# Block 8 of a fused deformable-convolution kernel: loaded whole into the opening's buffer, first convolution moved ahead of the first tap

## The edit

Block 8's x is loaded whole into `y[:, 0]` during step 7, as in the opening, and the loads through `x_sb` begin with block 9. In step 8 alone TensorE does, ahead of the first tap, the whole remaining first convolution of block 8, the transposes of its pixels and the offset convolution of block 7; the transposes of the offsets stay at the seventh tap index. ScalarE does the two activations of block 8's first convolution and the two pixel copies ahead of its first `corner0`; its copy of the offsets stays ahead of tap index 5. VectorE does the halo copies of block 8 ahead of its first interpolation. No other step changes, and no arithmetic.

```diff
--- before.py
+++ after.py
@@ -248,16 +248,16 @@
 
                 if low == 0:
                     sp.dma_start(y[:, 0], x[0]).then_inc(x_early[0], 16)
-                if low + 1 < LAG_B:
+                if low + 1 <= LAG_B:
                     if low >= 1:
                         sp.wait_ge(conv1_done, 2 * s)
                         sp.sem_inc(sp_waits, 1)
                     sp.dma_start(y[:, 1 - par], x[s + 1]).then_inc(x_early[1 - par], 16)
-                if "A" in on and low >= LAG_B:
+                if "A" in on and low > LAG_B:
                     sp.wait_ge(table_stored, 64 * s)
                     sp.sem_inc(sp_waits, 1)
                     sp.wait_ge(conv1_done, 2 * s)
-                    if low == LAG_B:
+                    if low == LAG_B + 1:
                         sp.wait_ge(weights_split, N_SPLIT)
                     sp.sem_inc(sp_waits, 1)
                     sp.dma_start(x_sb[:], x[s, :, 0:KC // 2, :]).then_inc(x_in, 16)
@@ -405,10 +405,10 @@
                     if ("next A" if ahead else "A") not in on:
                         return
                     b, blow, bpar = s + ahead, low + ahead, (par + ahead) % 2
-                    if blow < LAG_B:
+                    if blow <= LAG_B:
                         pe.wait_ge(x_early[bpar], 16 * (b // 2 + 1))
                     else:
-                        pe.wait_ge(x_in, 32 * (b - LAG_B) + 16 * (half + 1))
+                        pe.wait_ge(x_in, 32 * (b - LAG_B - 1) + 16 * (half + 1))
                     if blow == 0 and half == 0 and m == 0:
                         pe.wait_ge(w1_in, 16)
                     if 1 <= blow <= LAG_B and half == 0:
@@ -420,7 +420,7 @@
                             pe.wait_ge(coord, N_CRD * (b - 2) + CRD_PSUM_READ)
                     for k in chunks:
                         mm = pe.matmul(psA[m][:], w1_sb[:, half * KC // 2 + k, m * P:(m + 1) * P],
-                                       y[:, bpar, half * KC // 2 + k, :] if blow < LAG_B else x_sb[:, k, :],
+                                       y[:, bpar, half * KC // 2 + k, :] if blow <= LAG_B else x_sb[:, k, :],
                                        start=half == k == 0, stop=half == 1 and k == KC // 2 - 1)
                     if half == 1:
                         mm.then_inc(conv1_done, 1)
@@ -619,6 +619,12 @@
                     beside = {0: [lambda: conv1(0, 1), lambda: conv1(1, 0), lambda: conv1(1, 1)] + (
                         ahead[:1] + [turn_mid] + each(offconv, 0, 1) + ahead[1:] + [turn_offs]
                         if low < LAG_B - 1 else [turn_mid] + each(offconv, 0, 1) + [turn_offs] + ahead)}
+                if low == LAG_B:
+
+                    beside = {0: [lambda: conv1(0, 1), lambda: conv1(1, 0), lambda: conv1(1, 1), turn_mid] + each(
+                                  offconv, 0, 1),
+                              7: [turn_offs],
+                              8: [lambda: conv1(0, 0, ahead=1, chunks=[0])]}
                 for k in range(TAPS):
                     for f in beside.get(k, []):
                         f()
@@ -747,6 +753,8 @@
                                       ).then_inc(out_stored[m // 2], 16)
 
                 if low == LAG_B:
+                    for f in each(mid_relu, 0, 1) + each(pixels_copy, 0, 1):
+                        f()
                     corner0(0)
                     corner0(1)
 
@@ -771,6 +779,8 @@
                         8: each(out_relu, 4, 5),
                     }
                     last = each(deformed_relu, 0, 1) + each(out_relu, 6, 7)
+                if low == LAG_B:
+                    before = {5: [offs_copy]}
                 for k in range(TAPS):
                     for f in before.get(k, []):
                         f()
@@ -993,6 +1003,9 @@
                     beside[7] += c1[7] + c2[7] + c3[7] + [positions]
                     beside[8] += c1[8] + c2[8] + each(valT_low, 8) + c3[8] + [coordinates]
                 if low == LAG_B:
+
+                    beside[3].remove(halo_mid)
+                    halo_mid()
                     for c in range(1, 4):
                         interpolate(0, c)
                 for k in range(TAPS):
```

## What the kernel has to compute

```python
# layer 0, per image
out = relu(frozen_bn(conv2d(x, w1)))                 # 1x1, 1024 -> 256
offset = conv2d(out, w_off, pad=1, bias=b_off)       # 3x3, 256 -> 18
out = deform_conv3x3(out, offset, w2)                # 9 taps, each a bilinear gather of 4 corners
out = relu(frozen_bn(out))
x = relu(frozen_bn(conv2d(out, w3)) + x)             # 1x1, 256 -> 1024
# layer 1, grouped by 4, m a coarse 0/1 mask per group
out = relu(gconv(x * m, gw1)) * m                    # 1x1, 1024 -> 256
out = relu(gconv(out, gw2, pad=1)) * m               # 3x3, 256 -> 256
x = relu(gconv(out, gw3) + x)                        # 1x1, 256 -> 1024
```

## The kernel as it stood

| what | before |
|---|---|
| median of 3 runs | 2921.44 us (2916.69 to 2928.83) |
| profiled execution, its own time | 2910.46 us |
| profiled execution, span | 2908.6 us |
| TensorE (PE) busy | 2777.0 us (95%) |
| VectorE (DVE) busy | 2280.3 us (78%) |
| ScalarE (ACT) busy | 1226.3 us (42%) |
| GpSimd (POOL) busy | 1267.6 us (44%) |
| DMA | 864.68 MB, mean 297 GB/s |
| chain that ended last | PE 89%, DVE 5%, issue 3%, DMA 1%, ACT 1%, POOL 1% |

### One profiled run, no edit

The page is one execution under the profiler, slowest core; times in us unless marked ns, Lnnn a source line. Parts: engine busy times, 40 slices in busy tenths (PEclk is TensorE's granted clock), DMA queues, the critical chain, the costliest instruction groups (busy, mean ns, idle before and its releaser), DMA issues.

```text
span 2908.6 us, 46509 instructions
## 1 busy us (share of the span) xinstructions
PE 2777.0 (95%) x12960; PEld 1528.6 (53%) x12960; DVE 2280.3 (78%) x5216; ACT 1226.3 (42%) x2466; POOL 1267.6 (44%) x1159
## 2 busy tenths in 40 slices
PE   7978999999999999999999999999999999999998
PEld 3435555555545545555555555545555555555552
DVE  2138888887878888788887878888888888888871
ACT  1124444444444444344444444444444444444442
POOL 2035544544434534444443444534444455555530
PEclk9989999999999999999999999999999999999999
DMA  8779988888888889888888888989888888888862
GB/s 276 222 272 339 326 285 321 322 324 298 313 297 282 328 297 332 276 299 300 303 324 301 311 295 280 329 297 332 310 311 291 299 320 318 312 298 318 321 235 80
DMA packets 263148, 864.68 MB, mean 297 GB/s; under 512 B 31746, under 2 KB 72834, under 8 KB 254336
## 3 DMA queue, kind: packets, MB, share of 16 engines
q0 software_dynamic: 165888, 604.05, 58.7%
q1 hardware_dynamic: 78592, 190.68, 19.0%
q10 hardware_dynamic: 18432, 67.12, 5.7%
HBM read 747.72 MB, written 114.02 MB: 296 GB/s over the span
## 4 chain that ended last, share of the span: by engine, by line
PE 89%; DVE 5%; issue 3%; DMA 1%; ACT 1%; POOL 1%; DVEq 0%; SPq 0%; ACTq 0%; POOLq 0%
PE psA L422 14%; PE psR L533 14%; PE psD L513 9%; PE psD L514 9%; PE psD L515 9%; PE psR L565 9%; PE psV L494 9%; PE psR L582 4%; PE psR L546 4%; PE psA L461 3%; PE psR L588 3%; DVE val L951 2%; DVE y L934 1%; PE psD L461 1%; PE psA L441 1%
## 5 line engine op out<-in xcount | busy, mean ns | idle before, releaser
L387 POOL DMA_INDIRECT corners<-corner_tables,samples_in x1152 | 1252.6, 1087 | 1541.3 <-DVE val L951 1094.2
L951 DVE SCALAR_TENSOR_TENSOR val<-corners,samples_in,val 128x256 f32<-128x256 f32 x3456 | 1416.4, 477 | 84.1 <-issue 48.3
L715 ACT ACTIVATE valT_hi<-psV 128x512 fp32r<-128x512 f32 x576 | 311.7, 592 | 959.6 <-PE psD L515 763.4
L961 DVE TENSOR_TENSOR valT_lo<-psV,valT_hi 128x512 fp32r<-128x512 f32 x576 | 370.0, 684 | 247.8 <-ACT valT_hi L715 247.5
L701 ACT ACTIVATE val<-corners,samples_in 128x256 f32<-128x256 f32 x1152 | 490.4, 503 | 34.5 <-DMA corners<-corner_tables,samples_in 30.4
L513 PE MATMUL psD<-valT_hi,w_hi 128*128 128x512 f32 x1152 | 484.6, 421 | 0.4 <-DVE valT_lo L961 0.4
L533 PE MATMUL psR<-deformed,w_sb 128*128 128x512 f32 x1024 | 465.0, 596 | 12.5 <-DVE y L882 10.4
L514 PE MATMUL psD<-valT_hi,w_lo 128*128 128x512 f32 x1152 | 456.8, 397 | 0.0
L515 PE MATMUL psD<-valT_lo,w_hi 128*128 128x512 f32 x1152 | 455.8, 396 | 0.0
L422 PE MATMUL psA<-x_sb,w_sb 128*128 128x512 f32 x768 | 372.3, 626 | 33.7 <-DVE scratch L850 7.8
L494 PEld LDWEIGHTS psV<-const_sb,val 128*128 128x128 f32 x2304 | 261.2, 142 | 192.1 <-issue 118.5
(11 more groups left out here) (72 smaller groups left out, 1452.0 us busy)
## 6 DMA issues: line engine op xcount, KB each, us to landing
y<-in_x SPq DMA_DIRECT2D x128, 512.0 KB, 4.0
out<-y ACTq DMA_DIRECT2D x128, 512.0 KB, 3.2
x_sb<-in_x SPq DMA_DIRECT2D x48, 1024.0 KB
corner_tables<-x_sb SPq DMA_DIRECT2D x128, 256.0 KB, 4.9
corners<-corner_tables,samples_in POOLq DMA_INDIRECT x1152, 6.1
y<-in_x SPq DMA_DIRECT2D x8, 2048.0 KB, 10.9
corner_tables<-corners SPq DMA_DIRECT2D x8, 1139.0 KB, 8.6
samples_dram<-samples SPq DMA_DIRECT2D x32, 90.0 KB, 8.3
```

The source lines that it names most:

```text
L387: nc.gpsimd.indirect_dma_start(corners[:, slot, :], None, table, bass.IndirectOffsetOnAxis(ap=index[:, TAPS * t + k:TAPS * t + k + 1], axi ...
L715: nc.scalar.activation(valT_hi[:, m, :], psV[m][:], ACT.Copy).then_inc(valT_ready, 1)
L951: nc.vector.scalar_tensor_tensor(acc, corners[:, n % GS, corner * CMID:(corner + 1) * CMID], samples_in[:, bpar, w:w + 1], acc, ALU.mult, ...
L961: nc.vector.tensor_tensor(valT_lo[:, m, :], psV[m][:], valT_hi[:, m, :].bitcast(F32), ALU.subtract).then_inc(valT_rest, 1)
```

## Timing with the edit

About level: a run takes 0.2% less time than it did.

The kernel got a little faster: 2913.26 us median (2907.32 to 2924.31, 22 runs) against 2919.99 us (2913.62 to 2928.83, 22 runs). The ratio is 0.998, 95% interval 0.9971 to 0.9989, that is 5.8 us, between 3.2 and 8.5 us. The profiled execution of after has a span of 2910.1 us, 1.5 us more than the one of before (2908.6), so the two spans alone show no gain; step 8 has to be read by itself.

A forecast was written before the change was run, and what follows sets the result against it. TensorE was taken to bound the kernel nearly everywhere, but not step 8, paced by VectorE from the third tap. At most 10.5 us gained, minus 5 us for clock falls, gave about 6 us: 2915.0 us, between 2906 and 2925.

The forecast's parts named there:

- TensorE's wait of 7.40 us for x: Step 8, ahead of the second tap: TensorE waits 7.40 us for block 8's x; loading x during step 7 avoids this.
- The convolution's 7.03 us behind the second tap: Step 8: 7.03 us of first convolution behind the second tap's transposes would be gone.
- The second tap's transposes: Step 8 on TensorE: forecast to come at 203.5 us instead of 206.5.
- The first gather: Step 8: forecast to start near 178 us instead of 183.6, the sample load no longer held behind x.
- the offset convolution was to end near 195 us: TensorE ahead of step 8's taps: transposes and offset convolution end near 195 us, after the products near 189.
- Seven taps at 6.1 us, and two at half clock at 2.5 us each: Step 8, to the ninth tap's transposes: VectorE-paced taps reach 246 us; two taps at fallen clock lose 5 us.
- The later steps keep the gain: After step 8: the TensorE-bound steps keep the gain of about 6 us.
- The 32 products at 0.44 us each: TensorE, block 8's first convolution: 32 products run from about 175 us and end near 189.
- The rival of the forecast: Step 8: half clock through all seven taps, 60 us, ninth tap at 264 us, kernel 2929 us; no separate chance given.

## Review

### Why the prediction was right, and where its sum was off

The forecast was 2915.0 us, a gain of some 6 us with "within 0.5%" at 0.88; measured were 2913.26 us and a gain of 5.8 us (3.2 to 8.5).

- **The main cause.** Block 8's x is no longer loaded at the moment at which the first gathers need the DMA queues. Before, 1 MB of x was issued at 177.4 us, 0.5 us ahead of the 90 KB of samples that the gathers wait for, and the first gather began at 183.63 us; after, at 180.36 us. With the whole change and that small load held back to 177.75 us, as late as before but with no x ahead of it, the first gather still began at 180.68 us: the megabyte in front costs 3 us, the later issue 0.3. With the load alone changed, and all orders as before, the first gather began at 178.82 us and step 8 ended 10.7 us earlier than before, and the kernel took 2915.75 us against 2921.16 us (ratio 0.9985, 0.9974 to 0.9996, a gain of 1.2 to 7.6 us; why not all of the 10.7 us of the trace shows there is open). With that same load and the first gather held back to 183.34 us the kernel took 2923.41 us against 2921.65 us (ratio 1.0, 0.9985 to 1.0015), and of the 7.6 us gained up to the second tap's transposes (198.90 us against 206.50) 4.8 us were gone (203.68). Up to there the larger part passes through the start of the gathers. At the end of step 8 6.4 of the 10.7 us were gone, but 2.7 of these lie in a ScalarE wait that the profile doesn't explain. What the rest is made of was not isolated; the second half of x (1 MB at 192.3 us before) no longer lies among the gathers either.
- **TensorE's wait of 7.40 us for x** was named first in the forecast, and it was not what paid: with x early and the gathers late, TensorE waited 15.4 us ahead of the first tap, for corners, where before it had waited 7.40 us for x and then 5.79 us more for corners. A wait of the engine that is the bottleneck elsewhere was here only the first part of a longer wait for something else.
- **The convolution's 7.03 us behind the second tap** were forecast to be gone. They are, and they were paid for in front: ScalarE takes its first corner at 191.43 us instead of 183.38 us with the load alone, and the second tap's transposes come at 203.25 us instead of 198.90. That costs 4.35 us, and the way to the third tap is then 4.05 us shorter (7.89 against 11.94 us). The whole change ended step 8 at 263.80 us, the load alone at 261.36 us, so the new order gave nothing on top. The order alone, without the early load, made the kernel 0.7% slower (0.46% to 0.93%), 2940.0 us; of the 19.2 us that its step 8 ended later, some 8 lie in one tap of 15.1 us, behind a ScalarE wait that the profile doesn't name.
- **The second tap's transposes** were put at 203.5 us; measured 203.25. The first gather was put near 178 us and came at 180.36. That slip did no harm: ScalarE, busy with block 8's copies until 191.4 us, was not waiting yet. Another slip makes the hit partly luck: the offset convolution was to end near 195 us and ended at 200.7, since TensorE paused between its last products. In the kernel whose next loads were held back, with shorter pauses, the second tap's transposes came at 201.63 us.
- **Seven taps at 6.1 us, and two at half clock at 2.5 us each**, put the ninth tap at 246 + 5 = 251 us; measured 251.17, with other parts. An undisturbed tap took 5.96 us; the 6.1 us were the sum of two rows of VectorE (4.83 and 1.28 us) that overlap by 0.1 us, and already before the change they repeated every 5.94 us (237.44 to 243.38). Three taps lost clock, not two, and less each: 7.89, 7.04 and 7.01 us, together 4.1 us above 5.96. The clock was back inside the tap each time (eight transposes 1.94 or 1.62 us, or the middle products 0.63 us, but the last products 0.39 to 0.40 us, as at full clock), where the forecast had let a whole tap run at the low level. The missing term is a late tap: the fourth tap lasted 8.12 us, 2.2 us too long, and ScalarE waited 1.49 and 1.08 us for corners in it, with the DMA share at 1.03. The 2 MB of loads issued at 204.7 us are not shown to be the reason: with them held back to 228.3 us the same tap lasted 9.28 us. The sizes made up for each other: 7 x 5.96 + 4.1 + 2.2 = 48.0 us from 203.25, against 47.9 measured.
- **A term that was not in the sum**: from the ninth tap's transposes to step 9 it took 12.63 us instead of 15.35, because these products ran at full clock (granted 1.00, before 0.85 in that stretch). So step 8 gained 8.3 us and not 6.
- **"The later steps keep the gain"**: they did, to 0.01 us over the next four steps. It shows in the medians and not in the profiled pair of spans (2908.6 and 2910.1 us), where the longer ones among the later steps (88 to 93 us instead of some 84) fell otherwise.
- **The 32 products at 0.44 us each** were 32 instructions of 16 products; the time was right (175.00 to 188.90 us, 189 said).
- **The rival of the forecast**, a clock at half through all seven taps and 2929 us, did not come: the clock was 0.85 to 0.91 in the stretches from 206.5 to 249 us.

The Trainium skill, "TensorE: Matmul & The Clock Gate", Part 1, gives 1.2 GHz and 2.4 GHz as the clock's two levels; the trace agrees, with eight transposes in 1.94 us at a granted 0.50 and in 1.04 to 1.16 us at 1.00. The Trainium skill, "DMA: Bandwidth & Descriptors", section "Where 436 GB/s comes from", puts the ceiling of the ports at 435 GB/s; in the two traces the stretches with a share of 1.01 to 1.03 moved 368 to 415 GB/s, so they lie below it by 5 to 15%.

What stays open: in each of the six kernels built to test this, though not in the two that were compared, ScalarE stood once or twice in step 8 with no releaser named by the profile, for 1.4 to 11.2 us (10.97 us in one case, with the DMA share at 1.03); its undisturbed wait for a tap is 2.3 to 3.3 us. These waits move the end of step 8 by 2 to 8 us from kernel to kernel, so the 2.4 us between the load alone and the whole change are not clear of them, and the times of the two do not differ. The Trainium skill, "Runtime: NRT & Kernel Launch", section "Instruction fetch mechanics", says that each engine fetches its next block of instructions through a DMA queue of its own while it executes; late blocks behind full queues would look like this. Two of the waits speak against it: with the products added (5.76 us, to 258.57 us) and with the gathers held (3.48 us, to 259.10 us) the traces have no packet in any instruction queue from 252 to 260.5 us. What the falls of the clock cost was read from rows only: three more products in each tap kept the clock up from 208 us on, but at 2.74 us they made TensorE itself the bound of the tap (6.25 us), and step 8 ended 3.4 us later than with the change, 2.2 us of it behind one of those ScalarE waits.

### What to carry to other kernels

At the start of a gather-fed stage, look at what is issued just ahead of the small load that the gathers wait for: a large transfer there delays the whole chain, and here moving it into the slack of the stage before was worth more through the gathers (4.8 of 7.6 us at the second tap) than through the wait for it on the busiest engine. Before taking work out of a pipeline's taps, ask what it will delay where it goes: here 4.35 us in front bought 4.05 us behind. For a change of 0.2%, compare the start of the next stage in both traces, look there for waits without a named releaser (here worth 2 to 8 us in a single execution), and use the medians of many runs only to see that the lead arrives.

### What the runs showed of the hardware beyond what was expected

- 1 MB of x issued 0.5 us ahead of a 90 KB load stretched the way from that load's issue to the first gather from 2.9 to 5.7 us. Issued 3.5 us earlier, right behind 1 MB of stores, the same load took 6.2 us in the whole change and 4.5 us with the load of x alone changed (174.36 to 178.82 us).
- An fp32 product 128x512 appears as two matmul instructions: three of them were six in the trace and 2.74 us at full clock, 0.91 us each.
- TensorE's offset convolution, 3.98 us for 35 of 40 instructions, then paused three times for 0.94 to 1.04 us between single matmuls with no releaser named (196.12 to 198.97 us), in a stretch with a DMA share of 1.02.
- In the traces of before and after, eight of the eighteen steps from 13 to 30 took 88 to 93 us and the others 83.6 to 86.1 us, at places that differ between the two.
